# Attention probabilities on one Trainium2 core: split into fp16 halves before the transpose, and transposed by one DMA per head

## The chip, the core and the metric

One core of one Trainium2 chip runs the whole program in one launch. The metric is the device time of one execution in microseconds (us); lower is better.

## What is computed

A transformer block with modulated layer norms, on x of shape (4, 512, 256) in fp32. Its attention has 16 heads of 128 dimensions, rotary embedding and a causal mask:

```
q, k, v = heads(h @ W.T + b)                      # (4, 16, 512, 128) each
q, k = apply_rope(q), apply_rope(k)
scores = einsum('bhqd,bhkd->bhqk', q, k) / sqrt(128)
weights = softmax(where(causal, scores, min), -1)
context = einsum('bhqk,bhkd->bhqd', weights, v)
x = x + ga * (merged(context) @ Wo.T + bo)
x = x + gb * ffn(layernorm(x) * (1 + cb) + sb)    # ternary weights, squared relu, rms norm
```

Per batch element and head the causal scores are four tiles of 128 queries (qt = 0 to 3) with 128, 256, 384 and 512 keys, 1280 columns of 128 partitions together. There are 64 such heads.

## The kernel before

Every large fp32 product is made of fp16 matmuls. Each operand is held as a high half (its fp16 rounding) and a low half (what the rounding left), and `product(..., three(a, b))` adds high*high, high*low and low*high.

The work is a pipeline over steps n = 0 to 66, one head per step, in groups of four steps (`quad`). Each engine has its own program, and its instructions run in the order written in its own `quad`; semaphores tie the engines together. In step n TensorE does, in this order: the q and the k projection of head n into q_bank and k_bank; matmuls of a layer norm, in some steps; `turn_probs` for uses 0 and 1 (8 transposes of 128x128 fp32 tiles of head n-3 against an identity, into t_bank); the scores of head n-2 into the three banks of s_bank (`scores`); `turn_probs` for use 2 (2 transposes); a half of the values of a pair of heads (`project_values`); the context of head n-4 (`apply_values`) into ctx_bank; and in part of the steps a chunk of the feed-forward part of the batch element before (`expand`, `contract`), both through t_bank.

How the probabilities travel before the change: VectorE negates, masks and takes row maxima in place in s_bank (`row_maxima`, L946); ScalarE takes the exponentials in place and their row sums (`exponentials`, L695). In the next step VectorE inverts the sums (`invert_sums`, L924), ScalarE scales the 512-column tile into prob in SBUF, in fp32 (`scale_wide`, L767), and VectorE scales the other three (`scale_probs`, L931). TensorE transposes the ten 128x128 tiles (L1272). ScalarE makes the high half of what is in t_bank, times 1024, into pT_split (`turned_high`, L675, 3 per head), and VectorE the low half (`turned_low`, L939, 3 per head). `apply_values` of the step after reads pT_split. prob and pT_split each have two slots, one for even and one for odd heads; s_bank has one. The scores of the next head may overwrite a bank of s_bank when prob has been written from it.

The rotary embedding goes another way: ScalarE evacuates q and k into biased (`evacuate`, L662); SyncE (SP) issues two DMAs for each that swap the halves of 64 partitions (`swap_halves`, L458, 4 per step, 128 KB each, SBUF to SBUF); VectorE multiplies by the cosine (`times_cos`, L906); GpSimd (POOL) multiplies what was swapped by the sine and adds (`rotate`, L563 and L566, 4 per step); ScalarE makes the high halves (`split_rotated`, L689), GpSimd the low ones (L583). GpSimd also adds squares of the feed-forward part (`add_squares`, L590) in part of the steps. All DMAs of the kernel are issued by SP, in the order of its program.

After the last step of head 16 of a batch element follows `out_product`. For the first batch element it also builds the ternary weights on ScalarE, VectorE and GpSimd, in tiles that share memory with prob slot 0.

Of the kernel before, what the change touches and what calls it, by code (L numbers as in the profile page):

```python
# [27 lines left out]
F16 = mybir.dt.float16  # L28
BF16 = mybir.dt.bfloat16
ALU = mybir.AluOpType  # L30
# [3 lines left out]
P = 128  # L34
# [4 lines left out]
QT = S // P  # L39
J = 4  # L40
QUADS = H // J
PAIR = 2
# [21 lines left out]
NARROW_TILES = [qt for tiles in S_BANKS[1:] for qt in tiles]  # L64
WIDE = S_BANKS[0][0]

T_OFF = {0: 0, 1: 512, 3: 896, 2: 1024}
T_USES = [(0,), (1, 3), (2,)]


def adaln_block(nc, xT, wqkvT, bqkv, woT, bvT, bo, wfc, wproj, cT, wmod, rope, out):
    with ExitStack() as ctx:
        def sb(name, shape, dt):
            return ctx.enter_context(nc.sbuf_tensor(name, shape, dt))
# [17 lines left out]
        prob = sb("prob", [P, 2, S_COLS], F32)  # L92
        pT_split = sb("pT_split", [P, 2, 2, S_COLS], F16)
# [74 lines left out]
        def pbank(name, shape=(P, 512), dt=F32):  # L168
# [30 lines left out]
        s_psum, max_done, exp_done, rcp_done, wide_done, prob_done = map(  # L199
            sem, ("s_psum", "max_done", "exp_done", "rcp_done", "wide_done", "prob_done"))  # L200
        pT_hi = sem("pT_hi")
# [173 lines left out]
        def t_width(use):  # L375
            return min(S, S_COLS - use * S)

        def t_cols(use):
            return slice(use * S, use * S + t_width(use))

# [4 lines left out]
        def low_pending(first, h_lag, j):  # L385

            return not first and (j > 0 or h_lag > 0)

# [9 lines left out]
        def _(sp):  # L398
# [222 lines left out]
        def _(act):  # L621
# [77 lines left out]
            def quad(g, b, h_lead, h_lag, uses, first=False, drain=False, after=None, ffn=None):  # L699
                for j in range(J):  # L700
# [11 lines left out]
                    if normalise:  # L712
                        scale_wide(n, 1 - j % 2)
# [12 lines left out]
                    for use in range(2 if normalise else 0):  # L726
                        turned_high(n, j, use, uses)
# [11 lines left out]
                    if normalise:  # L739
                        turned_high(n, j, 2, uses)  # L740
# [22 lines left out]
            def scale_wide(n, slot):  # L763

                act.wait_ge(rcp_done, n - 2)
                o, w = S_OFF[WIDE], P * (WIDE + 1)
                nc.scalar.activation(prob[:, slot, o:o + w], s_flat[:, o:o + w], ACT.Copy,  # L767
                                     scale=row_rcp[:, slot, WIDE:WIDE + 1]).then_inc(wide_done, 1)

# [39 lines left out]
            def out_product(b, uses):  # L809
# [5 lines left out]
                else:  # L815
                    act.wait_ge(rope_done, 2 * (H + J))
                    for k in range(PIECES):
# [53 lines left out]
        def _(dve):  # L871
# [50 lines left out]
            def invert_sums(n, slot):  # L922
                dve.wait_ge(exp_done, n * 4 - 8)
                nc.vector.reciprocal(row_rcp[:, slot], row_sum[:, slot]).then_inc(rcp_done, 1)  # L924

            def scale_probs(n, slot):

                dve.wait_ge(rcp_done, n - 2)
                for qt in NARROW_TILES:
                    o, w = S_OFF[qt], P * (qt + 1)  # L930
                    nc.vector.tensor_scalar(prob[:, slot, o:o + w], s_flat[:, o:o + w],  # L931
                                            row_rcp[:, slot, qt:qt + 1], None, ALU.mult).then_inc(prob_done, 1)

            def turned_low(n, j, use, uses):

                _, bank = uses.next()
                dve.wait_ge(pT_hi, n * 3 + (use - 8))
                hi, lo = (pT_split[:, (j + 1) % 2, t, t_cols(use)] for t in range(2))
                nc.vector.scalar_tensor_tensor(out=lo, in0=bank[:, 0:t_width(use)], scalar=P_SCALE, in1=hi,  # L939
                                               op0=ALU.mult, op1=ALU.subtract).then_inc(t_free, 1)  # L940
# [21 lines left out]
            def quad(g, b, h_lead, h_lag, uses, first=False, drain=False, after=None, ffn=None):  # L962
                for j in range(J):
                    n = g * J + j
                    project, split, score, normalise, value = runs(first, drain, j)
                    if normalise:
                        invert_sums(n, 1 - j % 2)
                        scale_probs(n, 1 - j % 2)
# [9 lines left out]
                    for use in range(2 if normalise else 0):  # L978
                        turned_low(n, j, use, uses)
# [24 lines left out]
                    if normalise:  # L1004
                        turned_low(n, j, 2, uses)
# [98 lines left out]
            def out_product(b, uses):  # L1104
                ctx_low(b * H + H, H - 1)
                if isinstance(b, int) and b == 0:
                    dve.wait_ge(pT_hi, len(T_USES) * (H + 1))
# [98 lines left out]
        def _(pe):  # L1206
# [43 lines left out]
            def scores(n, j, fresh, bank):  # L1250
# [3 lines left out]
                if not fresh:  # L1254
                    pe.wait_ge(*((wide_done, n - 2), (prob_done, n * 3 - 7), (prob_done, n * 3 - 6))[bank])
# [5 lines left out]

            def turn_probs(n, j, use, uses):

                u, bank = uses.next()
                pe.wait_ge(t_free, u - 1)
                pe.wait_ge(wide_done, n - 2)
                pe.wait_ge(prob_done, n * (QT - 1) - 2 * (QT - 1))
                for kt in T_USES[use]:
                    for qt in range(kt, QT):
                        o = T_OFF[kt] - S * use + (qt - kt) * P  # L1270
                        of = S_OFF[qt] + kt * P
                        last = nc.tensor.transpose(bank[:, o:o + P], prob[:, (j + 1) % 2, of:of + P], ident[:, :])  # L1272
                last.then_inc(t_full, 1)

            def apply_values(n, j, split):

                pe.wait_ge(t_free, split)
                if n == 4:
                    pe.wait_ge(gate_step, 8)
                else:  # L1280
                    pe.wait_ge(ctx_free, n - 4)
                for kt in range(QT):
                    w = (QT - kt) * P
                    parts = three(lambda t: v_split[:, j // PAIR, t, kt, j % PAIR * HD:(j % PAIR + 1) * HD],
                                  lambda t: pT_split[:, j % 2, t, T_OFF[kt]:T_OFF[kt] + w])
                    last = product(ctx_bank[:, kt * P:S], parts, start=kt == 0, stop=kt == QT - 1)
                last.then_inc(ctx_psum, 1)
# [11 lines left out]
            def quad(g, b, h_lead, h_lag, uses, first=False, drain=False, after=None, ffn=None):  # L1299
# [7 lines left out]
                for j in range(J):  # L1307
# [13 lines left out]
                    for use in range(2 if normalise else 0):  # L1321
                        turn_probs(n, j, use, uses)
                    for bank in range(len(S_BANKS) if score else 0):
                        scores(n, j, first and j == 2, bank)
                    if normalise:
                        turn_probs(n, j, 2, uses)
# [212 lines left out]
```

## Time and profile before

| | us |
|---|---|
| median of 3 executions | 774.92 (774.26 to 775.15) |
| the profiled execution, its own time | 772.29 |
| span of that execution, first to last instruction | 770.5 |
| TensorE matmuls busy | 724.3 |
| VectorE busy | 618.0 |
| ScalarE busy | 594.8 |
| GpSimd busy | 556.6 |

What lies around the span is 772.29 - 770.5 = 1.8 us. The mean granted TensorE clock was 0.983 of full speed. Busy time is a union over an engine's instructions: two that overlap in its pipeline count once. Durations of single instructions add up to more than that.

### The profile page before, as it was taken

The numbers are of one execution on the slowest core, as the hardware profiler recorded it, in microseconds if no ns is written. First come the engines' busy times: TensorE is split into PE (matmuls) and PEld (weight loads), VectorE is DVE, ScalarE is ACT, GpSimd is POOL, SyncE is SP. The second block draws the span as 40 slices with busy tenths as digits, with TensorE's granted clock in tenths as the row PEclk, the third lists the DMA queues.
The fourth block names the chain that finished last, engine by engine and source line by source line (L and its number), as shares of the span: only waits on it lengthen the run. The fifth ranks groups of instructions, "written<-read, shape, count | busy, mean of one in ns | idle before, by whom it ended". The sixth has DMA issues, their size and how long they took to land.

```text
span 770.5 us, 14516 instructions
## 1 busy us (share of the span) xinstructions
PE 724.3 (94%) x4570; PEld 443.5 (58%) x4570; DVE 618.0 (80%) x1433; ACT 594.8 (77%) x1360; POOL 556.6 (72%) x443
## 2 busy tenths in 40 slices
PE   5799999999989899999999999999999999998977
PEld 4265565666536566666645666666645666665533
DVE  2868998999788999898837999888806999886446
ACT  3669998999748889898827889888817889886446
POOL 1268999899777878888655979888745979884004
PEclk8889999999999999999999999999999999999999
DMA  7544444244203222223202322222202322220001
GB/s 247 151 123 110 110 112 114 65 100 108 83 0 83 56 55 57 56 56 83 56 28 69 69 57 55 56 55 56 56 28 68 70 56 56 56 56 1 1 0 55
DMA packets 32137, 53.38 MB, mean 69 GB/s; under 512 B 5312, under 2 KB 8896, under 8 KB 32064
## 3 DMA queue, kind: packets, MB, share of 16 engines
q1 hardware_dynamic: 32064, 52.48, 26.3%
q8 instruction: 37, 0.61, 0.3%
q14 instruction: 36, 0.29, 0.1%
HBM read 16.81 MB, written 2.10 MB: 25 GB/s over the span
## 4 chain that ended last, share of the span: by engine, by line
PE 77%; DVE 14%; ACT 4%; issue 3%; DMA 1%; SPq 0%; POOLq 0%; POOL 0%; DVEq 0%; ACTq 0%
PE t_bank L1210 15%; PE q_bank L1210 15%; PE k_bank L1210 14%; PE ctx_bank L1210 12%; PE s_bank L1210 11%; PE t_bank L1272 7%; DVE pT_split L939 2%; DVE s_bank L946 2%; DVE turned L906 2%; PE t_bank L1232 1%; DVE prob L931 1%; DVE h_split L898 1%; PE t_bank L1238 1%; DMA pT_split<-in_wmod 1%; DVE w_split L874 1%
## 5 line engine op out<-in xcount | busy, mean ns | idle before, releaser
L566 POOL TENSOR_TENSOR rotated<-rotated,turned 128x512 f32<-128x512 f32 x126 | 180.5, 1433 | 9.9
L563 POOL TENSOR_TENSOR rotated<-swapped,cos_sin 128x512 f32<-128x512 f32 x126 | 161.1, 1278 | 33.2 <-DMA swapped<-biased 33.0
L939 DVE SCALAR_TENSOR_TENSOR pT_split<-t_bank,pT_split 128x512 f16<-128x512 f32 (+1 forms) x192 | 109.6, 597 | 34.6 <-ACT pT_split L675 34.2
L695 ACT ACTIVATE s_bank<-s_bank,neg_max 128x512 f32<-128x512 f32 (+3 forms) x256 | 129.2, 507 | 4.6 <-DVE neg_max L946 4.6
L675 ACT ACTIVATE pT_split<-t_bank 128x512 f16<-128x512 f32 (+1 forms) x192 | 94.2, 523 | 41.2 <-PE t_bank L1272 39.4
L946 DVE CUSTOM_DVE_ANT_0 s_bank<-s_bank,mask 128x512 f32<-128x512 f32 (+3 forms) x256 | 120.1, 513 | 1.0 <-PE s_bank L1210 1.0
L583 POOL TENSOR_TENSOR k_split<-rotated,k_split 128x512 f16<-128x512 f32 x63 | 73.3, 1164 | 59.7 <-ACT k_split L689 58.7
L1210 PE MATMUL s_bank<-k_split,q_split 128*128 128x512 f16 (+3 forms) x768 | 114.8, 299 | 0.2 <-DVE k_split L920 0.2
L1210 PE MATMUL ctx_bank<-pT_split,v_split 128*128 128x512 f16 (+3 forms) x768 | 114.8, 299 | 0.0
L1210 PE MATMUL q_bank<-h_split,w_split 128*128 128x512 f16 x384 | 97.2, 391 | 11.6 <-DVE turned L906 4.5
L1272 PE MATMUL t_bank<-ident,prob 128*128 128x128 f32 x640 | 93.5, 274 | 12.5 <-DVE pT_split L939 4.7
L1210 PE MATMUL t_bank<-w_split,h_split 128*128 128x256 f16 x768 | 94.5, 273 | 1.3 <-DVE pT_split L939 0.8
L1210 PEld LDWEIGHTS ctx_bank<-pT_split,v_split 128*128 128x128 f16 x768 | 72.5, 98 | 38.9
L1272 PEld LDWEIGHTS t_bank<-ident,prob 128*128 128x128 f32 x640 | 74.7, 140 | 34.6 <-issue 14.7
L1210 PE MATMUL k_bank<-h_split,w_split 128*128 128x512 f16 x384 | 94.5, 383 | 0.0
L1210 PEld LDWEIGHTS s_bank<-k_split,q_split 128*128 128x128 f16 x768 | 67.0, 98 | 37.2 <-issue 0.7
L583 POOL TENSOR_TENSOR q_split<-rotated,q_split 128x512 f16<-128x512 f32 x63 | 74.4, 1182 | 18.1 <-ACT q_split L689 18.1
L767 ACT ACTIVATE prob<-s_bank,row_rcp 128x512 f32<-128x512 f32 x64 | 45.2, 706 | 52.5 <-DVE row_rcp L924 52.4
L931 DVE TENSOR_SCALAR prob<-s_bank,row_rcp 128x384 f32<-128x384 f32 (+2 forms) x192 | 81.2, 479 | 2.3
L1210 PEld LDWEIGHTS t_bank<-w_split,h_split 128*128 128x128 f16 x768 | 73.4, 98 | 13.5 <-DVE pT_split L939 5.0
L590 POOL TENSOR_TENSOR scratch<-scratch 128x512 f32<-128x512 f32 x26 | 34.5, 1327 | 46.6 <-ACT scratch L780 46.6
L1210 PEld LDWEIGHTS q_bank<-h_split,w_split 128*128 128x128 f16 x384 | 36.8, 100 | 53.0 <-issue 8.5
(167 smaller groups left out, 1198.7 us busy)
## 6 DMA issues: line engine op xcount, KB each, us to landing
swapped<-biased SPq DMA_DIRECT2D x256, 128.0 KB, 2.3
residual<-in_wqkvT SPq DMA_DIRECT2D x6, 512.0 KB, 6.8
arena<-in_wqkvT SPq DMA_DIRECT2D x5, 512.0 KB, 7.1
scratch<-in_woT SPq DMA_DIRECT2D x4, 512.0 KB, 4.4
residual<-in_xT SPq DMA_DIRECT2D x4, 512.0 KB, 3.9
out_T<-residual SPq DMA_DIRECT2D x8, 256.0 KB, 2.4
x_in<-in_xT SPq DMA_DIRECT2D x3, 512.0 KB, 4.0
arena<-in_wmod SPq DMA_DIRECT2D x1, 1024.0 KB, 5.9
```

Source lines behind the costliest of these rows:

```text
L563: nc.gpsimd.tensor_tensor(rotated[:, i], swapped[:, i], cos_sin[:, 1], ALU.mult).then_inc(rope_sin, 1)
L566: nc.gpsimd.tensor_tensor(rotated[:, i], rotated[:, i], turned[:, i], ALU.add).then_inc(rope_done, 1)
L583: nc.gpsimd.tensor_tensor(to[:, o, 1], rotated[:, i], to[:, o, 0], ALU.subtract).then_inc(low, 1)
L590: nc.gpsimd.tensor_tensor(ffn_acc, ffn_acc, square, ALU.add).then_inc(f_summed, 1)
L675: nc.scalar.activation(pT_split[:, (j + 1) % 2, 0, t_cols(use)], bank[:, 0:t_width(use)], ACT.Copy, scale=P_SCALE).then_inc(pT_hi, 1)
L695: nc.scalar.activation(s_flat[:, o:o + w], s_flat[:, o:o + w], ACT.Exp, bias=neg_max[:, j % 2, qt:qt + 1], scale=-1.0, accum_out=row_sum[: ...
L767: nc.scalar.activation(prob[:, slot, o:o + w], s_flat[:, o:o + w], ACT.Copy, scale=row_rcp[:, slot, WIDE:WIDE + 1]).then_inc(wide_done, 1)
L931: nc.vector.tensor_scalar(prob[:, slot, o:o + w], s_flat[:, o:o + w], row_rcp[:, slot, qt:qt + 1], None, ALU.mult).then_inc(prob_done, 1)
L939: nc.vector.scalar_tensor_tensor(out=lo, in0=bank[:, 0:t_width(use)], scalar=P_SCALE, in1=hi, op0=ALU.mult, op1=ALU.subtract).then_inc(t_f ...
L946: last = nc.vector.tensor_tensor_reduce(s_flat[:, o:o + w], s_flat[:, o:o + w], mask[:, S - w:S], -1.0, NO_MIN, ALU.add, ALU.min, neg_max[ ...
L1210: last = nc.tensor.matmul(dst, lhsT, rhs, start=start and i == 0, stop=stop and i == len(parts) - 1)
L1272: last = nc.tensor.transpose(bank[:, o:o + P], prob[:, (j + 1) % 2, of:of + P], ident[:, :])
```

## The change

`scale_wide`, `scale_probs`, `turn_probs`, `turned_high` and `turned_low` go. In their place, from s_bank directly:

- VectorE scales the four row sums by 1/1024 and inverts them (two small instructions, with a wait between them).
- ScalarE writes the high half of each of the four tiles, s_bank times the reciprocal, into prob_split (the memory of prob seen as fp16) (`probs_high`).
- VectorE writes the low half of each, with the same product less the high half (`probs_low`).
- SP issues one transposing DMA per head, from 128 partitions x 2560 fp16 to 20 blocks of 128x128 in pT_split (`turn_probs` on SP), behind the swaps of the step.
- The scores of a bank wait for the low halves of its tiles; `apply_values` waits for the DMA; its fp16 tiles lie in another order, so that one head takes 15 matmuls with the same 3840 columns in place of 12.

```diff
+        prob_split = prob[:, :, :].bitcast(F16).rearrange("p s (t n) -> p s t n", t=2)
...
+            def turn_probs(n):
+
+                head = head_normalised(n)
+                sp.wait_ge(p_lo, tiles_split(head, QT))
+                if head > 1:
+                    sp.wait_ge(ctx_psum, head - 1)
+                sp.dma_start_transpose(out=pT_split[:, head % 2].rearrange("p t (a n) -> p (t a) n", n=P),
+                                       in_=prob_split[:, head % 2].rearrange("p t n -> p (t n)"))\
+                    .then_inc(pT_landed[head % 2], 16)
...
+                    if runs(first, drain, j)[3]:
+                        turn_probs(n)
...
-            def turned_high(n, j, use, uses):
-
-                u, bank = uses.next()
-                act.wait_ge(t_full, u + 1)
-                if not (isinstance(n, int) and n < 5):
-                    act.wait_ge(ctx_psum, n - 4)
-                nc.scalar.activation(pT_split[:, (j + 1) % 2, 0, t_cols(use)], bank[:, 0:t_width(use)], ACT.Copy,
-                                     scale=P_SCALE).then_inc(pT_hi, 1)
...
+            def probs_high(n):
+
+                head = head_normalised(n)
+                act.wait_ge(rcp_done, head + 1)
+                if head > 1:
+                    act.wait_ge(pT_landed[head % 2], landed(head - 2))
+                for qt in P_ORDER:
+                    o, to, w = S_OFF[qt], P_OFF[qt], P * (qt + 1)
+                    nc.scalar.activation(prob_split[:, head % 2, 0, to:to + w], s_flat[:, o:o + w], ACT.Copy,
+                                         scale=row_rcp[:, head % 2, qt:qt + 1]).then_inc(p_hi, 1)
...
+            def invert_sums(n):
+
+                head = head_normalised(n)
+                dve.wait_ge(exp_done, tiles_split(head, QT))
+                nc.vector.tensor_scalar(row_rcp[:, head % 2], row_sum[:, head % 2], 1.0 / P_SCALE, None, ALU.mult).then_inc(sum_scaled, 1)
+                dve.wait_ge(sum_scaled, head + 1)
+                nc.vector.reciprocal(row_rcp[:, head % 2], row_rcp[:, head % 2]).then_inc(rcp_done, 1)
+
+            def probs_low(n):
+
+                head = head_normalised(n)
+                for qt, tiles in zip(P_ORDER, (1, 3, 3, 4)):
+                    o, to, w = S_OFF[qt], P_OFF[qt], P * (qt + 1)
+                    dve.wait_ge(p_hi, tiles_split(head, tiles))
+                    hi, lo = (prob_split[:, head % 2, part, to:to + w] for part in range(2))
+                    nc.vector.scalar_tensor_tensor(out=lo, in0=s_flat[:, o:o + w], scalar=row_rcp[:, head % 2, qt:qt + 1],
+                                                   in1=hi, op0=ALU.mult, op1=ALU.subtract).then_inc(p_lo, 1)
...
-                    pe.wait_ge(*((wide_done, n - 2), (prob_done, n * 3 - 7), (prob_done, n * 3 - 6))[bank])
+                    pe.wait_ge(p_lo, tiles_split(head_normalised(n), (1, 3, 4)[bank]))
...
-            def turn_probs(n, j, use, uses):
-
-                u, bank = uses.next()
-                pe.wait_ge(t_free, u - 1)
-                pe.wait_ge(wide_done, n - 2)
-                pe.wait_ge(prob_done, n * (QT - 1) - 2 * (QT - 1))
-                for kt in T_USES[use]:
-                    for qt in range(kt, QT):
-                        o = T_OFF[kt] - S * use + (qt - kt) * P
-                        of = S_OFF[qt] + kt * P
-                        last = nc.tensor.transpose(bank[:, o:o + P], prob[:, (j + 1) % 2, of:of + P], ident[:, :])
-                last.then_inc(t_full, 1)
...
+                head = n - 4
+                pe.wait_ge(pT_landed[head % 2], landed(head))
```

In `out_product` of the first batch element ScalarE and VectorE wait for the transposing DMA of head 16 before they use the shared memory.

## Rows read from the trace of the kernel before

**Rows 1.** The page: busy time of each engine; then its chain, shares by line.

```profile
PE 724.3 (94%) x4570; PEld 443.5 (58%) x4570; DVE 618.0 (80%) x1433; ACT 594.8 (77%) x1360; POOL 556.6 (72%) x443
...
PE t_bank L1210 15%; PE q_bank L1210 15%; PE k_bank L1210 14%; PE ctx_bank L1210 12%; PE s_bank L1210 11%; PE t_bank L1272 7%; DVE pT_split L939 2%; DVE s_bank L946 2%; DVE turned L906 2%; PE t_bank L1232 1%; DVE prob L931 1%; DVE h_split L898 1%; PE t_bank L1238 1%; DMA pT_split<-in_wmod 1%; DVE w_split L874 1%
```

**Rows 2.** The chain, 440 to 480 us: start, duration, what.

```profile
453.55 1.29 PE q_bank L1210 x6
...
456.14 0.87 PE t_bank L1272 x8
457.01 1.63 PE s_bank L1210 x12
458.64 0.22 PE t_bank L1272 x2
...
466.13 1.63 PE s_bank L1210 x12
```

**Rows 3.** Busy time by window: stretch, length, each engine; clock, DMA share, GB/s.

```profile
471.78:480.89 9.11, 9.11 (x63) 5.95 (x62) 8.61 (x21) 8.81 (x23) 8.87 (x8) 1.00 0.26 59
...
490.00:501.00 11.00, 10.96 (x71) 6.65 (x70) 9.28 (x22) 8.87 (x22) 8.85 (x8) 1.00 0.22 51
```

**Rows 4.** The same view, two steps of the first batch element.

```profile
160.88:177.74 16.86, 16.80 (x118) 11.02 (x116) 16.72 (x42) 15.99 (x39) 16.01 (x13) 1.00 0.38 94
```

**Rows 5.** Groups by form, 444 to 559 us: count, busy us, mean ns; idle before.

```profile
L939 DVE SCALAR_TENSOR_TENSOR pT_split<-t_bank,pT_split 128x512 f16<-128x512 f32 x24 | 15.5, 687 | 3.1 <-ACT pT_split L675 3.1
L675 ACT ACTIVATE pT_split<-t_bank 128x512 f16<-128x512 f32 x24 | 13.0, 595 | 3.8 <-PE t_bank L1272 3.8
L767 ACT ACTIVATE prob<-s_bank,row_rcp 128x512 f32<-128x512 f32 x12 | 8.5, 705 | 7.1 <-DVE row_rcp L924 7.1
L931 DVE TENSOR_SCALAR prob<-s_bank,row_rcp 128x384 f32<-128x384 f32 x12 | 7.4, 618 | 0.4
...
L695 ACT ACTIVATE s_bank<-s_bank,neg_max 128x384 f32<-128x384 f32 x12 | 6.7, 559 | 0.0
L695 ACT ACTIVATE s_bank<-s_bank,neg_max 128x256 f32<-128x256 f32 x13 | 6.0, 465 | 0.0
L931 DVE TENSOR_SCALAR prob<-s_bank,row_rcp 128x256 f32<-128x256 f32 x12 | 5.7, 477 | 0.0
...
L939 DVE SCALAR_TENSOR_TENSOR pT_split<-t_bank,pT_split 128x256 f16<-128x256 f32 x12 | 5.1, 422 | 0.0
...
L695 ACT ACTIVATE s_bank<-s_bank,neg_max 128x128 f32<-128x128 f32 x13 | 4.6, 351 | 0.0
L675 ACT ACTIVATE pT_split<-t_bank 128x256 f16<-128x256 f32 x12 | 4.5, 372 | 0.4
L931 DVE TENSOR_SCALAR prob<-s_bank,row_rcp 128x128 f32<-128x128 f32 x12 | 4.1, 343 | 0.0
...
L924 DVE RECIPROCAL row_rcp<-row_sum 128x4 f32<-128x4 f32 x12 | 2.1, 174 | 0.6 <-ACT s_bank L695 0.6
```

**Rows 6.** The swaps' line: issue ns min/median/max on SP's queue; landing.

```profile
L458 SPq DMA_DIRECT2D swapped<-biased x256: 461/560/1465, 24.7 to 690.9; - x128
...
DMA to landing us min/median/max: 2.2/2.3/4.3
```

**Rows 7.** Timeline of one step: start, duration, what.

```profile
455.69 3.71 SPq L458 DMA_DIRECT2D swapped<-biased  x4
...
459.99 1.27 POOL L563 TENSOR_TENSOR rotated<-swapped,cos_sin 128x512 f32<-128x512 f32 x1
...
464.96 1.10 SPq L458 DMA_DIRECT2D swapped<-biased  x2
```

**Rows 8.** The chain behind the first `out_product`, 200 to 240 us.

```profile
213.48 10.36 PE k_bank L1210 x48
223.84 3.52 issue
```

**Rows 9.** One line's instructions: ns min/median/max, first and last start us.

```profile
L767 ACT ACTIVATE prob<-s_bank,row_rcp x64: 669/711/742, 42.5 to 717.5; 128x512 f32<-128x512 f32 x64
```

More of the change, by code:

```diff
@@ L63 @@
 S_BANKS = [(3,), (2, 0), (1,)]
[L64 to L68, printed above, removed]
+P_OFF = {1: 0, 0: 256, 2: 384, 3: 768}
+P_ORDER = [qt for tiles in S_BANKS for qt in tiles]
 def adaln_block(nc, xT, wqkvT, bqkv, woT, bvT, bo, wfc, wproj, cT, wmod, rope, out):
@@ L387, in low_pending, with head_normalised, tiles_split, landed @@
             return not first and (j > 0 or h_lag > 0)
+        def head_normalised(n):
+            return n - 3
+        def tiles_split(head, tiles):
+            return head * QT + tiles
+        def landed(head):
+            return 16 * (head // 2 + 1)
         def runs(first, drain, j):
@@ L712, in quad @@
                     if normalise:
-                        scale_wide(n, 1 - j % 2)
+                        probs_high(n)
                     if project:
@@ L725, in quad @@
                             squares = uses.next()
-                    for use in range(2 if normalise else 0):
-                        turned_high(n, j, use, uses)
                     if project:
@@ L816, in out_product @@
                     act.wait_ge(rope_done, 2 * (H + J))
+                    act.wait_ge(pT_landed[H % 2], landed(H))
                     for k in range(PIECES):
@@ L920, in first_low @@
                 nc.vector.tensor_tensor(to[:, 0, 1], rotated[:, i], to[:, 0, 0], ALU.subtract).then_inc(low, 1)
[L922 to L940, printed above, removed]
+            def invert_sums(n):
[12 more added lines that the diff above has]
+                                                   in1=hi, op0=ALU.mult, op1=ALU.subtract).then_inc(p_lo, 1)
             def row_maxima(n, j, bank):
@@ L966, in quad @@
                     if normalise:
-                        invert_sums(n, 1 - j % 2)
-                        scale_probs(n, 1 - j % 2)
+                        invert_sums(n)
+                        probs_low(n)
                     for norm, piece in norm_pieces(g, j):
@@ L977, in quad @@
                         times_cos(n, 0, q_swap, q_cos, h_lead + j, first and j == 0)
-                    for use in range(2 if normalise else 0):
-                        turned_low(n, j, use, uses)
                     if filling(n):
@@ L1106, in out_product @@
                 if isinstance(b, int) and b == 0:
-                    dve.wait_ge(pT_hi, len(T_USES) * (H + 1))
+                    dve.wait_ge(pT_landed[H % 2], landed(H))
                     for k in range(PIECES):
@@ L1281, in apply_values, with values, turned_tiles, of @@
                     pe.wait_ge(ctx_free, n - 4)
+                head = n - 4
+                pe.wait_ge(pT_landed[head % 2], landed(head))
+                def values(kt):
+                    return lambda part: v_split[:, j // PAIR, part, kt, j % PAIR * HD:(j % PAIR + 1) * HD]
+                def turned_tiles(kt):
+                    def of(part):
+                        tiles = pT_split[:, head % 2, part]
+                        if kt == QT - 1:
+                            return tiles[:, P_OFF[kt] + kt * P:S_COLS]
+                        return tiles[:, 0:P_OFF[QT - 1] + P_OFF[2]].rearrange("p (a n) -> p a n", n=P_OFF[2])\
+                            [:, max(kt, 1) - 1:, kt * P:(kt + 1) * P]
+                    return of
+                product(ctx_bank[:, 0:P], three(values(0), lambda part: pT_split[:, head % 2, part, P_OFF[0]:P_OFF[0] + P]))
                 for kt in range(QT):
[L1283 to L1286, printed above, removed]
+                    to = ctx_bank[:, max(kt, 1) * P:S]
+                    if kt < QT - 1:
+                        to = to.rearrange("p (a n) -> p a n", n=P)
+                    last = product(to, three(values(kt), turned_tiles(kt)), start=kt == 0, stop=kt == QT - 1)
                 last.then_inc(ctx_psum, 1)
@@ L1320, in quad @@
                         norm_step(piece, norm, uses)
-                    for use in range(2 if normalise else 0):
-                        turn_probs(n, j, use, uses)
                     for bank in range(len(S_BANKS) if score else 0):
                         scores(n, j, first and j == 2, bank)
-                    if normalise:
-                        turn_probs(n, j, 2, uses)
                     if g < QUADS and j == PAIR:
```

19 lines of the change are left out of this document (3 added, 16 removed).

## The prediction

> **What bounds the kernel now.** First the page: TensorE is busy for 724.3 us, far ahead of the others, and the chain that ended last is nearly all TensorE lines; the transposes, L1272, are 7% of it, some 54 us [rows 1]. Then the chain in order of time, for one step beside the feed-forward part: from one start of the scores to the next it takes 466.13 - 457.01 = 9.12 us with no piece of another engine, and the transposes in it are 0.87 + 0.22 = 1.09 us [rows 2]. That is the price of ten transposes where they stand; their single durations overlap and would say more. Then the windows, which say how close the others are behind. In a step with a chunk of the feed-forward part and its added squares ScalarE is busy for 8.81, VectorE for 8.61 and GpSimd for 8.87 of 9.11 us. In a step that also holds a contraction they are at 8.87, 9.28 and 8.85 of 11.00 [rows 3]. In two steps of the first batch element they are at 15.99, 16.72 and 16.01 of 16.86 us, 8.43 per step [rows 4]. So TensorE sets the pace, but in most steps the next engine is only 0.2 to 0.4 us behind. Taking 1.09 us from TensorE can't give 1.09 us everywhere.
>
> How long a step is on average I need later. The first and the last scaling of a wide tile start 675.0 us apart, with 63 steps between them [rows 9], and three times `out_product` lies between, twice 10.36 us of TensorE each [rows 8]: (675.0 - 62.2) / 63 = 9.73 us.
>
> **What the change removes and adds.** TensorE loses 1.09 us per head, 64 x 1.09 = 70 us in all, the ceiling of the gain. The context has 15 matmuls for 12 with the same columns; I cost that at nothing, since the loads of weights are busy for only 5.95 of 9.11 us [rows 3]; if each of the three cost a load in full it would be 0.3 us.
>
> VectorE loses two low halves of 512 columns and one of 256 (2 x 0.687 + 0.422) and three scalings (0.618 + 0.477 + 0.343), 3.23 us [rows 5]. It gains four low halves straight from s_bank: 0.687 for 512 and 0.422 for 256 by the same instruction from t_bank, 0.618 and 0.343 for 384 and 128 by the scalings of those widths, 2.07 us, and one small instruction as long as the reciprocal, 0.17 [rows 5]. Net -1.0 us.
>
> ScalarE loses 2 x 0.595 + 0.372 and 0.705, 2.27 us. It gains four high halves: 0.705 for the wide one, which is the same instruction, and 0.559, 0.465 and 0.351 by the exponentials of these widths, 2.08 us [rows 5]. The count of instructions is the same. Net -0.2 us, so its 8.8 us stay about 8.6 to 8.8. GpSimd's work stays.
>
> SP gains one DMA per head of 128 x 2560 x 2 = 655,360 bytes. The trace shows no transposing DMA, so I bound it. The nearest rows are the swaps: same queue, SBUF to SBUF, issued in 0.56 us and landed after 2.3 us [rows 6]; four of them, 512 KB, are 0.26 of 9.11 us on all engines [rows 3], 2.4 us, or 221 GB/s. At that rate the new DMA takes 3.0 us, and its fixed part adds about 1.7 to the landing. That is the low end. The far end is that the queue works per 128x128 block: twenty times the issue of 0.56 us, 11.2 us [rows 6]. I take a value near the low end, 3 to 5 us, because the new DMA is like the swaps in all but the order of its elements. Is it hidden? Its data are ready when the last low half is written, about 3.5 us into a step, and `apply_values` reads them late in the next, some 13 us later. What it can delay is what stands behind it: the swaps of the next step. SP is done with a step's swaps at 455.69 + 3.71 = 459.40 and issues the next at 464.96, so 5.6 us are free [rows 7]. The q swap has landed at 455.69 + 0.56 + 2.3 = 458.55, and GpSimd takes it at 459.99 [rows 6, 7], 1.4 us more. Below some 5.5 to 7 us the new DMA costs nothing. ScalarE may not overwrite prob_split before the DMA of two heads earlier has landed; that is two steps of cover.
>
> For this DMA the Trainium skill speaks for both ends. "Advanced Engine Details and Errata", section "X-Bar Transpose (TRN2)", has transposing DMAs about as fast as plain ones, which by its figure of 350 GB/s would be an estimated 1.9 us and leave the sum as it is. "VectorE: DVE Perf Modes", section "The three transpose paths", has 1309 ns for one 128x128 block by DMA against 390 ns by TensorE, which for twenty blocks in a row would be an estimated 26 us. This trace shows neither; its transposes on TensorE cost 0.109 us each in the chain.
>
> **A new hand-over.** s_bank has one slot. Now a bank is free when the low half is written, behind the high half, behind the two small inversions. The end of TensorE's last chunk is followed on VectorE by its evacuation, about 0.75 us, then the sums, 2 x 0.17 and two hand-overs, some 0.45; the first high half, 0.71; the first low half, 0.69: 2.6 us, against the q and k projections of the next head, 2 x 1.29 = 2.6 [rows 2, 5]. The first bank is ready just in time. The second waits for the low halves of 384 and 128 columns, at 3.6 us, where TensorE could begin it at 2.6 + 0.65 = 3.25: a wait of 0.3 us in steps that TensorE bounds. Behind the high halves, which take ScalarE 2.1 us where the wide scaling took 0.7, stands the evacuation of q and with it the q swap and VectorE's times_cos; they come 1.4 us later, about the spare time that GpSimd had.
>
> `out_product` of the first batch element now waits for the DMA of head 16. TensorE stands there for 3.52 us behind the ternary weights [rows 8], so a late start of these counts in full; but the low halves of head 16 are written early in the step before, some 5 us ahead. I cost it at nothing.
>
> **The sum**, over 65 steps. Full feed-forward steps without contraction (5 for each of three batch elements, 15): bound by ScalarE at 8.8 and GpSimd at 8.87, so 0.15 us each, 2.3. Steps with a contraction (12): others at 8.9 of 11.0, so TensorE's 1.09 less the 0.3 of the hand-over, 0.8 each, 9.6. Other steps of the last three batch elements (21), with fewer instructions on ScalarE but in part with layer norms, whose own chains through VectorE stand between: 0.6 each, 12.6. Steps of the first batch element (17): GpSimd at 8.0 of 8.43 allows 0.4 each, 6.8. In all 31.3 us. The profiled execution becomes 772.3 - 31.3 = 741.0. The median of the runs shown is 774.9, 2.6 above the profiled one, so the forecast is 744 us. Its own range is 728 to 764: below, GpSimd and ScalarE pack better than their busy time says; above, the hand-over costs 0.3 us in every step.
>
> **Rivals.**
>
> *The step gets no shorter.* ScalarE is within 0.3 us of the step, and its order is now exponentials, sums on VectorE, four high halves. It already stood for 7.1 us in twelve heads before the wide scaling, waiting for the sums [rows 5], 0.6 each. If the second small instruction adds 0.3 to that and nothing absorbs it, ScalarE alone holds full steps at 9.1 and more, and the late q swap takes the rest. Against it: in a contraction step there are 2 us of room. Then 772 to 776.
>
> *The transposing DMA is longer than the gap on SP's queue.* One mechanism: SP and the DMA engines serve in order, so the swaps come late, GpSimd waits for them, and the step becomes T + 4 x 0.56. With T for the new DMA and a step of 9.73 - 0.5 = 9.2 after the gain, it begins to cost at T = 7.0, and ends above the time before from T = 7.5. At T = 8.5 the step is 10.7, and the time 744 + 63 x 1.5 = 840. For it: the plain byte rate is only a guess for a transfer that scatters 2-byte elements. Against: nothing in the trace.
>
> *The queue works per block.* T = 11.2, the step 13.4: 744 + 63 x 4.2 = 1009 us. And if blocks are moved one behind another at the rate at which a small DMA lands (20 x 2.3 = 46 us), more than 3000. By the page's 1309 ns the step would be an estimated 28 us, and the time near 1930.
>
> **How the numbers follow.** Forecast, the DMA hidden and 10 to 47 us gained: 0.58. No shorter step, within 0.2%, which is about what a measurement of this kernel can tell from no change: 0.07. DMA somewhat too long, 777 to 880: 0.15. Per block or worse: 0.18. A gain beyond the range, or between 764 and 773: 0.02. So faster 0.60, same 0.07, slower 0.33. The range goes from 728 to 880 and leaves out 0.19, nearly all of it the per-block case; the far bound is left out as the single unlikely end.
>
> **What would show it.** L1272 gone, and TensorE's chain in a full step q, k, scores, values, context, chunk with no gap above 0.3 us before the scores. VectorE's busy time near 618 - 60, ScalarE's near 590. GpSimd or ScalarE at 97% or more of a full step of about 8.95 us; contraction steps near 10.2. The transposing DMA landing in under 7 us, `apply_values` never waiting for it, GpSimd's waits for the swaps still small. Wrong would be: a landing beyond 7 us, L563 waiting for the swaps in every step, SP issuing without a pause, TensorE waiting in front of the context or for q_split and k_split, and its granted clock dropping in such gaps.

## The result, and the profile after

The changed kernel is slower by 1.6%: 785.88 us median (784.92 to 788.05) against 774.59 for the kernel before, a ratio of 1.0159 with a 95% interval from 1.0122 to 1.0197. The forecast was 744 us. The measured time lies inside the stated range, but on the other side of no change, and that it lies inside is luck: the part of the range above 777 us was put there for a DMA that takes too long, and the DMA is not what cost the time (e3 below). The rival that came nearest is the first, *the step gets no shorter*: it named the second small instruction, at 0.3 us and by way of ScalarE, and stopped at 776.

The page of the changed kernel: span and busy times, then the chain by engine and by line, then groups with busy us, mean ns, and the idle time in front.

```profile
span 784.0 us, 13364 instructions
...
PE 677.7 (86%) x4122; PEld 378.9 (48%) x4122; DVE 613.5 (78%) x1369; ACT 577.6 (74%) x1360; POOL 556.9 (71%) x443
...
DVE 49%; PE 22%; ACT 16%; issue 9%; POOL 2%; DMA 1%; SPq 0%; POOLq 0%; DVEq 0%; ACTq 0%
DVE prob L945 11%; DVE s_bank L952 9%; ACT prob L774 6%; PE q_bank L1212 5%; DVE row_rcp L934 5%; PE k_bank L1212 5%; PE t_bank L1212 5%; DVE turned L914 5%; ACT s_bank L702 4%; PE s_bank L1212 3%; PE ctx_bank L1212 3%; DVE v_split L966 3%; DVE arena L958 3%; DVE x_in L1031 1%; DVE w_split L882 1%
...
L1212 PE MATMUL s_bank<-k_split,q_split 128*128 128x512 f16 (+3 forms) x768 | 128.3, 306 | 67.6 <-DVE prob L945 64.6
L774 ACT ACTIVATE prob<-s_bank,row_rcp 128x512 f16<-128x512 f32 (+3 forms) x256 | 114.2, 531 | 89.4 <-DVE row_rcp L936 79.5
...
L945 DVE SCALAR_TENSOR_TENSOR prob<-s_bank,row_rcp,prob 128x512 f16<-128x512 f32 (+3 forms) x256 | 127.8, 546 | 52.4 <-ACT prob L774 52.4
...
L934 DVE TENSOR_SCALAR row_rcp<-row_sum 128x4 f32<-128x4 f32 x64 | 47.8, 746 | 8.7 <-ACT s_bank L702 7.7
```

TensorE's busy time fell by 46.6 us, and the chain left it: half of the chain is now VectorE, where it was TensorE by all the large lines of [rows 1]. TensorE stands 64.6 us in front of the scores for VectorE's low halves. VectorE's busy time was to fall by 60 us and fell by 4.5. One small row stands out: L934, the scaling of four row sums, 128x4, takes 746 ns on average. The inversion of the same tile takes 178.

SP's queue in the changed kernel, the transposing DMA (issue ns min/median/max, then landing us):

```profile
L470 SPq DMA_TRANSPOSE pT_split<-prob x64: 2992/3228/4676, 46.9 to 735.4; - x64
...
DMA to landing us min/median/max: 4.9/5.1/6.7
```

That is the value the prediction took, at its upper end: issued in 3.2 us, landed after 5.1, inside the 5.6 us that are free on SP's queue in [rows 7]; none of TensorE's waits is for this DMA.

The windows of a full feed-forward step with squares and of one with a contraction, against [rows 3]:

```profile
481.66:491.51 9.85, 8.35 (x55) 4.85 (x56) 9.06 (x21) 8.65 (x22) 8.85 (x8) 1.00 0.58 121
502.63:513.78 11.15, 10.25 (x64) 5.55 (x65) 8.96 (x22) 8.66 (x22) 8.87 (x7) 1.00 0.52 107
```

The first took 9.11 us before and takes 9.85. ScalarE and GpSimd are busy for 8.65 and 8.85 of it, as predicted, so neither fills it. VectorE is busy for 9.06, where about 7.6 was expected. The chain of that step, from the low halves of one head to those of the next (start, duration, what):

```profile
480.76 1.13 DVE prob L945 x2
481.89 0.14 issue
482.02 0.73 DVE prob L945 x2
482.76 0.60 DVE arena L958
...
483.40 0.53 issue
483.93 0.69 DVE s_bank L952
...
487.19 0.68 DVE v_split L966
487.87 0.60 DVE x_in L1031
488.46 1.19 DVE row_rcp L934
...
489.68 0.19 DVE row_rcp L936
...
489.89 0.70 ACT prob L774
490.59 0.03 issue
490.61 1.13 DVE prob L945 x2
```

Nearly all of it is VectorE, in the order of its program; 480.76 to 490.61 is the whole step of 9.85 us. Two pieces are new as waits: 1.19 us for L934, and 0.70 us in which VectorE has nothing to do but wait for ScalarE's first high half. In [rows 2] no such piece stood. The timeline around L934 says with whom it coincides:

```profile
488.36 1.26 POOL L579 TENSOR_TENSOR rotated<-swapped,cos_sin 128x512 f32<-128x512 f32 x1
...
488.39 1.26 DVE L934 TENSOR_SCALAR row_rcp<-row_sum 128x4 f32<-128x4 f32 x1
...
489.68 0.18 DVE L936 RECIPROCAL row_rcp<-row_rcp 128x4 f32<-128x4 f32 x1
489.70 1.27 POOL L582 TENSOR_TENSOR rotated<-rotated,turned 128x512 f32<-128x512 f32 x1
```

GpSimd's multiplication starts 0.03 us before L934 and ends at 489.62; L934 ends at 489.65. A step earlier it is the same, 478.50 + 1.27 against 478.54 + 1.25. It holds for the whole trace: in 55 of the 64 cases a GpSimd instruction of 128x512 is running when L934 starts, and L934 ends 23 to 31 ns after that one ends; in the other nine none is running, or it ends within 0.12 us, and L934 takes 152 to 171 ns. The inversion is a control: in the kernel before (L924, here below L934) 55 of the 64 inversions lie wholly inside a GpSimd instruction, and none takes more than 181 ns, though source and destination are the same kind of SBUF tile.

```profile
L934 DVE TENSOR_SCALAR row_rcp<-row_sum x64: 152/630/1277, 38.9 to 732.3; 128x4 f32<-128x4 f32 x64
```

```profile
L924 DVE RECIPROCAL row_rcp<-row_sum x64: 160/176/181, 42.3 to 717.2; 128x4 f32<-128x4 f32 x64
```

So the first theory (A): the small scaling waits for GpSimd to finish. "SBUF — State Buffer", section "Who interferes with whom", in the Trainium skill has the rule: VectorE and GpSimd share a pair of SBUF ports, a `tensor_scalar` from SBUF to SBUF can take both ports, and whoever comes second stands until the other is done. By that rule the trace agrees here; a destination in PSUM, or another engine, should free it.

### The profile page after: what moved, and what is told of

Read it like the earlier page. It is cut to its first block, busy times and chain, and to the rows that moved or that the text cites. A ratio compares the mean times of both kernels' runs of the same rounds, so it can differ in the third digit from the quotient of the medians.

```text
span 784.0 us, 13364 instructions
## 1 busy us (share of the span) xinstructions
PE 677.7 (86%) x4122; PEld 378.9 (48%) x4122; DVE 613.5 (78%) x1369; ACT 577.6 (74%) x1360; POOL 556.9 (71%) x443
## 4 chain that ended last, share of the span: by engine, by line
DVE 49%; PE 22%; ACT 16%; issue 9%; POOL 2%; DMA 1%; SPq 0%; POOLq 0%; DVEq 0%; ACTq 0%
DVE prob L945 11%; DVE s_bank L952 9%; ACT prob L774 6%; PE q_bank L1212 5%; DVE row_rcp L934 5%; PE k_bank L1212 5%; PE t_bank L1212 5%; DVE turned L914 5%; ACT s_bank L702 4%; PE s_bank L1212 3%; PE ctx_bank L1212 3%; DVE v_split L966 3%; DVE arena L958 3%; DVE x_in L1031 1%; DVE w_split L882 1%
## 5 line engine op out<-in xcount | busy, mean ns | idle before, releaser
L1212 PE MATMUL s_bank<-k_split,q_split 128*128 128x512 f16 (+3 forms) x768 | 128.3, 306 | 67.6 <-DVE prob L945 64.6
L774 ACT ACTIVATE prob<-s_bank,row_rcp 128x512 f16<-128x512 f32 (+3 forms) x256 | 114.2, 531 | 89.4 <-DVE row_rcp L936 79.5
L582 POOL TENSOR_TENSOR rotated<-rotated,turned 128x512 f32<-128x512 f32 x126 | 167.8, 1331 | 9.9
L945 DVE SCALAR_TENSOR_TENSOR prob<-s_bank,row_rcp,prob 128x512 f16<-128x512 f32 (+3 forms) x256 | 127.8, 546 | 52.4 <-ACT prob L774 52.4
L1212 PE MATMUL ctx_bank<-pT_split,v_split 128*128 128x128 f16 (+2 forms) x960 | 115.3, 273 | 2.5 <-issue 2.5
L1212 PEld LDWEIGHTS ctx_bank<-pT_split,v_split 128*128 128x128 f16 x960 | 83.1, 98 | 32.6 <-issue 3.7
L1212 PEld LDWEIGHTS k_bank<-h_split,w_split 128*128 128x128 f16 x384 | 38.1, 100 | 48.3 <-issue 3.5
L934 DVE TENSOR_SCALAR row_rcp<-row_sum 128x4 f32<-128x4 f32 x64 | 47.8, 746 | 8.7 <-ACT s_bank L702 7.7
L702 ACT ACTIVATION_READ_ACCUMULATOR s_bank<-s_bank,neg_max 128x1 f32 x256 | 53.5, 209 | 0.0
L1212 PE MATMUL q_bank<-arena,wo_split 128*128 128x512 f16 (+1 forms) x192 | 46.7, 401 | 5.7 <-DVE arena L958 5.7
```

What stands on the lines that cost most here:

```text
L582: nc.gpsimd.tensor_tensor(rotated[:, i], rotated[:, i], turned[:, i], ALU.add).then_inc(rope_done, 1)
L702: nc.scalar.activation(s_flat[:, o:o + w], s_flat[:, o:o + w], ACT.Exp, bias=neg_max[:, j % 2, qt:qt + 1], scale=-1.0, accum_out=row_sum[: ...
L774: nc.scalar.activation(prob_split[:, head % 2, 0, to:to + w], s_flat[:, o:o + w], ACT.Copy, scale=row_rcp[:, head % 2, qt:qt + 1]).then_in ...
L934: nc.vector.tensor_scalar(row_rcp[:, head % 2], row_sum[:, head % 2], 1.0 / P_SCALE, None, ALU.mult).then_inc(sum_scaled, 1)
L945: nc.vector.scalar_tensor_tensor(out=lo, in0=s_flat[:, o:o + w], scalar=row_rcp[:, head % 2, qt:qt + 1], in1=hi, op0=ALU.mult, op1=ALU.sub ...
L1212: last = nc.tensor.matmul(dst, lhsT, rhs, start=start and i == 0, stop=stop and i == len(parts) - 1)
```

## The experiments

Medians in us; "against before" is the ratio to the kernel before, run beside it on the same chip.

| kernel | median | against before (95% interval) |
|---|---|---|
| changed kernel | 785.9 | 1.0159 (1.0122 to 1.0197) |
| e1 sums in PSUM | 756.4 | 0.9776 (0.9740 to 0.9811) |
| e11 small scaling on ScalarE | 757.1 | 0.9768 (0.9730 to 0.9805) |
| e2 no factor 1024 | 749.1 | 0.9674 (0.9634 to 0.9714) |
| e10 context first | 767.7 | 0.9899 (0.9838 to 0.9960) |
| e4 sums in PSUM, context first | 737.7 | 0.9538 (0.9500 to 0.9577) |
| e8 no factor 1024, context first | 734.8 | 0.9491 (0.9464 to 0.9519) |
| e3 tiny DMA | 786.6 | 1.0172 (1.0134 to 1.0209) |
| e9 two half DMAs (on e4) | 737.6, one run | |
| e5 DMA twice (on e4) | 880.8 | 1.1388 (1.1349 to 1.1426) |
| e6 before + small scaling, SBUF | 807.7 | 1.0439 (1.0397 to 1.0480) |
| e7 before + small scaling, PSUM | 787.5 | 1.0174 (1.0133 to 1.0215) |

**e1, only the place of a 128x4 result.**

```diff
-                nc.vector.tensor_scalar(row_rcp[:, head % 2], row_sum[:, head % 2], 1.0 / P_SCALE, None, ALU.mult).then_inc(sum_scaled, 1)
+                scaled = s_flat[:, S_COLS:S_COLS + QT]
+                nc.vector.tensor_scalar(scaled, row_sum[:, head % 2], 1.0 / P_SCALE, None, ALU.mult).then_inc(sum_scaled, 1)
                 dve.wait_ge(sum_scaled, head + 1)
-                nc.vector.reciprocal(row_rcp[:, head % 2], row_rcp[:, head % 2]).then_inc(rcp_done, 1)
+                nc.vector.reciprocal(row_rcp[:, head % 2], scaled).then_inc(rcp_done, 1)
```

> The changed kernel, but the scaled sums (128x4) are written to a free corner of PSUM instead of SBUF; same instructions, same waits, same numbers. Theory A (the small scaling on VectorE, 0.16 us alone, is held up by a GpSimd instruction at an SBUF port, to 1.25 us in the feed-forward steps; 64 x 0.746 us against 64 x 0.17 us is 37 us, all of it in the loop through s_bank): with a destination in PSUM it takes 0.2 us in every step, and the time falls by 25 to 37 us, to 749 to 761 us. Rival B (the small instruction is held up for another reason, or its wait only fills time that the loop has anyway): the time stays within 5 us of 786.

756.4 us, 29.5 less than the changed kernel and now faster than before. The line's instructions in e1 (ns min/median/max), then two full steps of e1 in the view of the windows:

```profile
L935 DVE TENSOR_SCALAR s_bank<-row_sum x64: 146/155/167, 41.1 to 704.6; 128x4 f32<-128x4 f32 x64
```

```profile
459.88:468.52 8.64, 8.35 (x55) 4.86 (x56) 7.85 (x21) 8.61 (x22) 7.62 (x7) 1.00 0.67 138
468.52:477.45 8.93, 8.35 (x55) 4.85 (x56) 8.14 (x21) 8.65 (x22) 8.77 (x8) 1.00 0.65 134
```

The same instruction, never longer than 167 ns, although 55 of the 64 lie wholly inside a GpSimd instruction. Rival B falls. The first of the two steps has none of GpSimd's `add_squares` in it; it takes 8.64 us, with ScalarE busy for 8.61: here, and only once the stall is gone, stands the bound that the prediction gave for ScalarE. The second is the counterpart of the step of 9.85 us above. It takes 8.93, and its chain is still VectorE's, with 0.70 us in which it waits for ScalarE's first high half.

**e11, the same scaling on ScalarE, SBUF to SBUF.** An `activation` with scale 1/1024 right behind the last exponential writes row_rcp; VectorE only inverts.

> The changed kernel with the small scaling of the sums (128x4, SBUF to SBUF as in the change) moved from VectorE to ScalarE, right behind the last exponential. Theory A (it is VectorE's instruction that waits for GpSimd at the port; ScalarE does not wait there): about 0.2 us on ScalarE in every step, and a time near the kernel with the sums in PSUM, 750 to 762 us. If any instruction that writes this little tile in SBUF is held up: 775 us or more.

757.1 us; each of the 64 instructions (min/median/max):

```profile
L772 ACT ACTIVATE row_rcp<-row_sum x64: 205/205/207, 42.6 to 703.9; 128x4 f32<-128x4 f32 x64
```

The tile in SBUF is not the trouble. It is VectorE's `tensor_scalar` with source and destination in SBUF.

**e2, no factor 1024.** P_SCALE is 1, and `invert_sums` is one reciprocal again; the low halves hold correspondingly smaller numbers.

> The changed kernel without the factor 1024 on the probabilities (the high and low halves hold the plain probabilities, the context is not divided), so the small scaling and its wait are gone and the sums are inverted in one instruction as before the change. Theory A: another 0.2 us per step less than with the sums in PSUM, so 12 us less than that one, near 740 to 750 us. Rival B: 64 x 0.2 = 13 us less than the changed kernel at the most, 773 us or more.

749.1 us, 7.3 less than e1 where 12 were expected. The small instruction and its wait, even unhindered, are worth 0.11 us per head.

**e4 and e10, the low half of the context in VectorE's wait.**

```diff
                     if normalise:
                         invert_sums(n)
-                        probs_low(n)
-                    for norm, piece in norm_pieces(g, j):
-                        norm_step(piece, norm, uses)
-                    s = part_step(ffn, j)
                     if low_pending(first, h_lag, j):
                         ctx_low(n - 4, h_lag + j - 1)
+                    if normalise:
+                        probs_low(n)
+                    for norm, piece in norm_pieces(g, j):
+                        norm_step(piece, norm, uses)
+                    s = part_step(ffn, j)
```

> As with the sums in PSUM, and on VectorE the low half of the context (0.6 to 0.7 us) stands between the inversion and the low halves of the probabilities, where VectorE waits 0.76 us for ScalarE's first high half, instead of behind them. Theory A (the step is a loop through the single s_bank: low halves, then VectorE's other work, maxima, exponentials, inversion, high half): 0.6 us per step out of the loop, so another 15 to 38 us less than with the sums in PSUM, down to TensorE's own 8.0 us in plain steps. Rival D (ScalarE and GpSimd, busy 8.8 us of a full step, are the bound by then): no more than 5 us less.

> The changed kernel with only the order changed: VectorE's low half of the context between the inversion and the low halves of the probabilities; the small scaling still goes to SBUF and is still held up. If the wait of 0.8 us per head for the first high half and the held-up scaling are two separate terms of the same loop: about 18 us less than 786, 765 to 770 us. If the one hides the other: no more than 8 us less.

With the sums in PSUM (e4) 737.7 us, 18.6 less than e1; without (e10) 767.7, 18.2 less than the changed kernel. So the wait for the first high half is a term of its own, and the two add. VectorE's waits in front of the low halves, in e1 and then in e4 (us in total, times, longest):

```profile
DVE prob L946 <- ACT prob L774: 55.3, 64, 2.3
```

```profile
DVE prob L946 <- ACT prob L774: 16.2, 38, 1.5
```

39 us of waiting gone gave 18.6 us of time, as theory A had it; for the full steps rival D was right. From one start of the scores to the next, summed by kind of step over the two profiled executions (20 us apart), 11.5 us of it lie in the first batch element and 4.3 at the end of the last one; the 14 full steps without a contraction give only 1.0 together, because most of them were already at ScalarE's 8.64 us. Not all of the 11.5 is the wait: the eight low halves of wo_split (128x512, both inputs in SBUF) take 1.27 us each in e1 and 0.90 in e4, 3 us together, by where they fall beside GpSimd's work; that reason is not tested.

**e8, no factor 1024 and the low half of the context first.**

> The changed kernel without the factor 1024 and its small scaling, and with the low half of the context in VectorE's wait for the first high half. The two gains measured apart (756.4 - 749.1 = 7.3 and 756.4 - 737.7 = 18.6 us) add up if both shorten the same loop: 730 us. If ScalarE's 8.64 us per full step already bounds most steps, only the steps bound through VectorE gain: 734 to 738.

734.8 us (730.6 to 736.5), 5.1% faster than before. The median is 3.0 us below e4 and not 7.3, as the second forecast has it, but one run of five lies at 730.6, so this leans and does not decide. It is the fastest version found, 51 us below the changed kernel, with the transposing DMA in it.

**e3, almost no transposing DMA.** For heads from 2 on a DMA of 128 x 32 bytes stands in its place, so the kernel leaves out their transposed probabilities and its output is not the block's.

> The changed kernel with the transposing DMA only for heads 0 and 1; for the others a plain DMA of 128 x 32 bytes in its place, so the probabilities of the first heads are used for all. Theory A (the DMA is hidden: 3.2 us of issue, landed after 5.1 us, nobody waits for it): the time stays within 4 us of 786. Rival C (the DMA costs, by holding up the swaps on SP's queue and the DMA engines or by traffic in SBUF): the time falls by 10 us or more.

786.6 us against 785.9. The byte traffic of the DMA and its 3.2 us on SP's queue cost nothing in the changed kernel, whose full steps are 9.85 us long. For the faster kernels this was not run; in e4 GpSimd waits for the swaps 51.3 us in 23 places, where it was 33.0 us in 6 before the change, so there the queue may have begun to cost.

**e9 and e5, how much DMA there may be.** e9 issues two DMAs of ten blocks; e5 issues the whole DMA again once it has landed.

```diff
+                for again in range(2):
+                    if again:
+                        sp.wait_ge(pT_landed[head % 2], 32 * (head // 2) + 16)
                     sp.dma_start_transpose(out=pT_split[:, head % 2].rearrange("p t (a n) -> p (t a) n", n=P),
```

> As the kernel with the sums in PSUM and the context first (737.7 us), with two transposing DMAs per head, ten blocks each, in place of one with twenty. If SP's queue works per block, each is issued in half of 3.2 us, 1.6; if each has a large fixed part, in 2.5 us or more. Time: 737 to 742 us, since SP has 3 us to spare per step either way.

> As the kernel with the sums in PSUM and the context first (737.7 us), with the transposing DMA of each head issued twice, the second when the first has landed, so that SP is held for about 5.1 + 3.2 = 8.3 us per head and 10.7 with the swaps. By the rival of the prediction (the step becomes SP's time, T + 2.2 us, once that exceeds the step of about 9): 738 + 63 x 1.7 = 845 us, GpSimd waiting for the swaps in every step. If the swaps have more slack than the gap on SP's queue suggests: under 780 us.

e9, issue ns and landing us of the two halves:

```profile
L471 SPq DMA_TRANSPOSE pT_split<-prob x128: 1255/1491/2576, 49.4 to 689.2; - x128
...
DMA to landing us min/median/max: 3.5/3.6/5.4
```

1.49 us for ten blocks, 3.23 for twenty. The queue does work per block, as the rival had it, but at 0.16 us and not at 0.56. e5 took 880.8 us. Its waits, its chain by engine, and two of its rounds on SP's queue:

```profile
POOL rotated L582 <- DMA swapped<-biased: 187.0, 61, 30.5
PE ctx_bank L1217 <- DMA pT_split<-prob: 124.9, 54, 5.1
```

```profile
DMA 45%; SPq 30%; PE 12%; DVE 6%; issue 3%; ACT 3%; POOL 0%; POOLq 0%; DVEq 0%; ACTq 0%
```

```profile
506.34 8.92 SPq L473 DMA_TRANSPOSE pT_split<-prob  x2
515.37 2.46 SPq L462 DMA_DIRECT2D swapped<-biased  x4
517.92 8.63 SPq L473 DMA_TRANSPOSE pT_split<-prob  x2
```

SP goes round without a pause, 517.92 - 506.34 = 11.6 us for the first round shown, and the steps follow it: 75% of the chain is SP's queue and its DMAs. The mechanism of that rival is right. 845 us was expected, from a round of 10.7 us; the rounds are 10.7 to 11.6 us between 506 and 551 us, and the 36 us more fit that. TensorE's wait for the second landing, 125 us in all, was left out of that expectation; it lies beside the chain, which has TensorE in it for 12%, so it is no further term of the sum.

**e6 and e7, the small scaling added to the kernel before.** Its result is used by nobody.

```diff
+                nc.vector.tensor_scalar(spare_sum[:, slot], row_sum[:, slot], 1.0 / P_SCALE, None, ALU.mult).then_inc(sum_scaled, 1)
+                dve.wait_ge(sum_scaled, n - 2)
                 nc.vector.reciprocal(row_rcp[:, slot], row_sum[:, slot]).then_inc(rcp_done, 1)
```

> The kernel before the change, transposes on TensorE and all, with one instruction added: VectorE scales the four row sums into a spare 128x4 tile in SBUF and waits for it before the inversion; nobody uses the tile. Theory A (in the feed-forward steps this instruction stands for about 1.1 us behind a GpSimd instruction, and VectorE, busy 8.6 of 9.1 us, has no room for it): slower than the kernel before by 15 to 40 us, 790 to 815. Rival E (the delay only hurts where the hand-over through s_bank is new; before, TensorE's order hides it): within 5 us of the kernel before.

> The same addition to the kernel before, with its destination in the free corner of PSUM. Theory A: 0.2 us per step, most of it hidden behind TensorE; 0 to 8 us slower than the kernel before. Rival B (what costs is the extra instruction with its wait, not the place it writes to): as slow as the one that writes to SBUF.

One 128x4 instruction makes the kernel before 34 us slower when it writes to SBUF (807.7 against 773.3), and 14 us when it writes to PSUM. The difference of 20 us is the stall alone (mean 601 ns against 159). Rival E falls: the old order does not hide it. The 14 us miss my expectation of 0 to 8. They do not come from the steps of [rows 2], whose chain is only TensorE: from one start of the scores to the next a full step takes 9.20 us in e7 where it took 9.12, 1.2 us for all 14 without a contraction (in e6 9.93). Half of the 14 us, 7.1, lies in the first batch element, where VectorE was at 16.72 of 16.86 us [rows 4] and 0.2 us more on it comes through.

## Why the prediction was wrong

*TensorE loses 1.09 us per head.* Right as work, and the 15 matmuls of the context do cost nothing. In the last heads nothing else stands in TensorE's way; its chain there, before the change and after:

```profile
702.45 1.63 PE s_bank L1210 x12
...
705.60 1.63 PE ctx_bank L1210 x12
...
711.99 1.63 PE s_bank L1210 x12
```

```profile
718.82 1.63 PE s_bank L1212 x12
...
721.76 1.64 PE ctx_bank L1212 x15
...
727.29 1.63 PE s_bank L1212 x12
```

From scores to scores it takes 9.54 us before and 8.47 after, 1.07 less. The busy time of the whole kernel fell by 46.6 us and not by 70; where TensorE has to wait between matmuls the same twelve matmuls of the scores are booked longer (2.00 us at 481.66). With the other terms repaired (e4) the time is 737.7, below the 744 of the forecast.

*The DMA is hidden, 3 to 5 us.* Right for the changed kernel, and shown there by e3. It landed after 5.1 us. Two rules of the Trainium skill were weighed. The one of "Advanced Engine Details and Errata", section "X-Bar Transpose (TRN2)", is that transposing DMAs are about as fast as plain ones. The trace supports it: the second ten blocks add 5.1 - 3.6 = 1.5 us of landing for 327,680 bytes, an estimated 218 GB/s, beside 221 for the swaps of [rows 3]. Its 350 GB/s were not reached; the whole DMA, 655,360 bytes in 5.1 us, makes 129 GB/s with its fixed part. The other, an estimated 26 us for twenty blocks after the 1309 ns for one block of the Trainium skill's "VectorE: DVE Perf Modes", section "The three transpose paths", is far off for a DMA of twenty; no run here transposes one block by itself.

*One small instruction as long as the reciprocal, 0.17 us.* **This step failed.** It measured 0.746 us on average, 1.25 in the full feed-forward steps. I took its length from a row of the same tile and engine, but not the same operation, and did not ask what runs beside it on GpSimd, which is busy nearly without pause in [rows 3]. Worth 29.5 us (e1 against the changed kernel), most of the 42 us between forecast and measurement; e11 takes it away by another road and gives 28.8.

*Net -1.0 us on VectorE.* Even without the stall this came out smaller: in e1 VectorE is busy for 580.1 us, 38 less than before, where 60 were expected. **And a wait was left out, the second step that failed.** Before, VectorE scaled its own tiles at once; now each of its low halves stands behind a high half of ScalarE, and at the first one VectorE idles in every head, 52.4 us in all 64. I worked that hand-over out for TensorE, and not for VectorE, whose whole following program shifts with it. Where VectorE sets the pace, as it nearly did in [rows 4] with 16.72 of 16.86 us, the loss shows most. Two steps of the first batch element in the changed kernel, 16.86 us in [rows 4], with this wait and the stall in them:

```profile
164.17:184.22 20.05, 16.58 (x103) 9.70 (x103) 18.47 (x41) 15.35 (x39) 15.97 (x12) 0.91 0.71 156
```

The order that fills this wait is worth 18.6 us beside e1 and 18.2 beside the changed kernel (e10). The stall and the wait measured apart, 29.5 and 18.2 us, add up to 47.7; 785.9 - 47.7 = 738.2, and e4, which has both remedies, took 737.7.

*TensorE waits 0.3 us in front of the second bank.* Too small. In the changed kernel it waits 64.6 us in 56 heads for the low halves, 1.2 us each; in e4 still 30.4 us in 38.

*Full steps bound by ScalarE at 8.8 and GpSimd at 8.87.* Right for ScalarE once both are repaired, wrong for GpSimd. A full step of e4:

```profile
454.16:462.80 8.64, 8.35 (x55) 4.86 (x56) 7.92 (x21) 8.61 (x22) 7.43 (x7) 1.00 0.68 138
```

ScalarE is busy for 8.61 us of it, GpSimd for 7.43. The 8.87 of [rows 3] are GpSimd's in a step with `add_squares`, which not every full step has, so it is no bound on their mean. In the changed kernel itself ScalarE's bound was never reached.

*The end of the last batch element*, which I had not costed: TensorE there is idle for 5.72 us, for the low half of a context, which now comes behind the low halves of the probabilities. Before, the chain has 2.78 us without TensorE at that place. Windows of the changed kernel (columns as in [rows 3]):

```profile
706.00:712.00 6.00, 0.28 (x3) 0.05 (x2) 5.11 (x9) 4.88 (x15) 5.84 (x5) 0.90 0.52 98
712.00:716.00 4.00, 4.00 (x10) 1.41 (x11) 0.00 (x0) 1.10 (x2) 2.46 (x3) 0.50 0.87 164
724.00:728.00 4.00, 4.00 (x21) 1.81 (x19) 2.80 (x7) 2.00 (x5) 0.00 (x0) 1.00 0.00 0
```

In the 6.00 us of the first window TensorE is busy for 0.28. After that the granted clock is 0.50, 1.2 GHz, and the nine matmuls of the first output half take 4.02 us in the chain, where nine take 1.94 at 723.40, with the clock at 1.00, 2.4 GHz. From one start of the scores to the next it is 18.24 us there; it was 13.38 before the change, and is 11.74 in e4.

## What to carry to other kernels

Before a small VectorE instruction is added to a loop, look at what form it has and what GpSimd does at that moment. Here a `tensor_scalar` of 0.15 us lasted as long as the GpSimd instruction beside it, 1.25 us; a destination in PSUM or a place on ScalarE avoided that, and a reciprocal of the same size was never held up. When two engines take turns over one buffer, write out the cycle for each of them, with the idle time at every hand-over, and put work that is ready into that idle time. And when a change that removes 70 us of the leading engine's work ends slower, look at the smallest new instruction on the chain before the change itself is given up: here the same transposing DMA runs 5% faster than the kernel before.

## What the runs showed of the hardware that I had not expected

A `tensor_scalar` of 128x4 fp32 from SBUF to SBUF on VectorE takes 0.15 to 0.17 us alone and up to 1.28 us beside GpSimd's fp32 multiplications and additions of 128x512, ending 23 to 31 ns after them; with the destination in PSUM 0.15 to 0.17 in all 64 cases. A reciprocal of 128x4 from SBUF to SBUF takes 0.16 to 0.18 us beside the same GpSimd instructions. That the small scaling waits for GpSimd is shown by these ends, by e1 and by e11. That shared ports are the reason is the rule of the Trainium skill named above, which fits all of it; no run changed GpSimd's side. A transposing DMA SBUF to SBUF occupies SP's queue for 0.16 us per 128x128 fp16 block, and lands 20 blocks in 5.1 us.
